# A decoder layer: row-tiled scores, unnormalised probabilities and packed denominators

### Which function is being tuned?

```python
# cross-attention, B=16, n=64, 32 heads of 8
q = rope((x @ Wq).reshape(b, n, 32, 8), pos)
k = rope((ctx @ Wk).reshape(b, n, 32, 8), pos)
v = (ctx @ Wv).reshape(b, n, 32, 8)
logits = einsum('bqhd,bkhd->bhqk', q, k) / sqrt(8)
w = softmax(logits, axis=-1)
attn = einsum('bhqk,bkhd->bqhd', w, v).reshape(b, n, 256)
x = layernorm(x + attn @ Wout + bout)
# experts
h = rmsnorm(x) * norm_w
topk_w, topk_ids = top_k(softmax(h @ router_w.T), 4)      # then normalised to sum 1
y = sum_k topk_w[k] * (silu(h @ w1g[e_k]) * (h @ w1u[e_k])) @ w2[e_k]
x = layernorm(x + y + (silu(h @ sg) * (h @ su)) @ sd)
```

### What does the change do?

The scores of a unit are made by two matmuls of 64 contraction rows each, on the upper and the lower rows of the array, into two banks with 256 columns used in each; the spread keys take half the room (12 experts are loaded after the loop instead of 22). The probabilities are not normalised: exponentials go straight to the transposes. Matmuls with a 0/1 matrix add the denominators of four units into 64 columns of the output bank; one reciprocal per tile is spread over the rows by a second 0/1 matmul and VectorE multiplies it in. The lags become 3 and 4 steps, and GpSimd has no work per unit but the sends, of which those of the first two pairs are placed at steps 23 to 38; of the 36 steps the last is step 35.

```diff
+    RT = 2
+    RP = PAIRS // RT
+    RROWS = P // RT
...
-        EARLY = E - -(-KC * PAIRS * T // WE)
+        EARLY = E - -(-(KC * RP * T + 256 + 512) // WE)
...
-        probs = [region_w[:, 512 * i:512 * i + 512] for i in range(4)] + [keep[:, :], r1(KC * PAIRS * T, 512)]
+        probs = [region_w[:, 512 * i:512 * i + 512] for i in range(4)]
         PROBS = len(probs)
+        in_tile = r1(KC * RP * T, 2 * 4 * 4 * HD)
+        head_row = in_tile.rearrange("p (l j m) -> p l j m", l=2, j=4)
+        row_heads = r1(KC * RP * T + 256, 4 * P).rearrange("p (j m) -> p j m", j=4)
+        den_inv = sb("den_inv", [P, S])
...
-        SUM_LAG, T_LAG, PV_LAG = 2, 5, 6
-
-
-
-
-        AT = dict(y=(16, 24, 32), add=(16, 24, 32), gains=(15, 23, 31), norm=(19, 27), turned=(20, 28),
-                  h_out=(20, 28), copies=(22, 30), scored=(22, 30), route=(22, 30), weigh=(23, 31),
-                  ranked=(26, 34), place=(25, 33))
+        T_LAG, PV_LAG = 3, 4
+        STEPS = UNITS + PV_LAG
+        out_at = lambda tile: PV_LAG + 4 * tile + 3
+
+        def after_pair(lag):
+            return tuple(out_at(2 * i + 1) + lag for i in range(PR))
+        AT = dict(y=after_pair(3), add=after_pair(3), gains=after_pair(4), norm=after_pair(6), turned=after_pair(7),
+                  h_out=after_pair(7), copies=after_pair(7), scored=after_pair(8), route=after_pair(8), weigh=after_pair(8),
+                  ranked=after_pair(11), place=after_pair(11),
+                  inverse=tuple(out_at(t) + 1 for t in range(TT)), spread=tuple(out_at(t) + 2 for t in range(TT)))
+        SENDS = {out_at(2 * i + 1) + 12 + n: (i, n) for i in range(PR - 2) for n in range(2 * TOP)}
...
+            def spread_inverse(tile):
+                acquire(pe, ("inv", tile))
+                pe.wait_ge(den_ready, tile + 1)
+                for j in range(4):
+                    at = KC * P + (j % KC) * P + (j // KC) * S
+                    ins = mm(ps(("inv", tile))[:, at:at + S], row_heads[:, j, :], den_inv[:, :], start=True, stop=True)
+                complete(ins, ("inv", tile))
+
             def projected(i):
-                pe.wait_ge(*READ[("O", 2 * i + 1)])
+                pe.wait_ge(*READ[("inv", 2 * i + 1)])
...
-                    ins = mm(ps(("S", s))[:, :].rearrange("p (r k) -> p r k", r=PAIRS), qpe[:, g, b].rearrange("p l s -> p (l s)"),
-                             kbd[:, g, :, b * S:(b + 1) * S], start=True, stop=True)
+                    for h in range(RT):
+                        rows = slice(RROWS * h, RROWS * (h + 1))
+                        ins = mm(scores(s)[:, h], qpe[rows, g, b].rearrange("p l s -> p (l s)"),
+                                 kbd[rows, g, :, b * S:(b + 1) * S], start=True, stop=True, tile_position=(RROWS * h, 0))
                     complete(ins, ("S", s))
...
-                            ins = mm(ps(("O", tile))[32 * k:32 * k + 32, at:at + S], vbd_m[:, u * BLK + k, l, :],
-                                     probs_T[u % 2][:, k * P + l * S:k * P + (l + 1) * S], start=(l == 0), stop=(l == 1),
-                                     tile_position=(0, 32 * k))
+                            mm(ps(("O", tile))[32 * k:32 * k + 32, at:at + S], vbd_m[:, u * BLK + k, l, :],
+                               probs_T[u % 2][:, k * P + l * S:k * P + (l + 1) * S], start=(u % 4 == 0 and l == 0), stop=False,
+                               tile_position=(0, 32 * k))
+                    for k in range(BLK):
+                        for l in range(2):
+                            ins = mm(ps(("O", tile))[32 * k:32 * k + 32, KC * P:KC * P + S], head_row[:, l, u % 4, :],
+                                     probs_T[u % 2][:, k * P + l * S:k * P + (l + 1) * S], start=False,
+                                     stop=(u % 4 == 3 and l == 1), tile_position=(0, 32 * k))
...
+            link(v.memset(in_tile, 0.0))
+            for half in range(2):
+                for l in range(2):
+                    for copy in range(2):
+                        first = 4 * 4 * HD * l + 2 * half + l + 16 * copy
+                        ins = v.memset(in_tile[64 * half:64 * half + 64, first:first + 3 * (4 * HD + 4) + 1:4 * HD + 4], 1.0)
+            ins.then_inc(head_rows, 1)
...
                 dve.wait_ge(*READ[("kT", i)])
-            for r in range(PAIRS):
+            dve.wait_ge(*READ[("q", LINEAR_UNITS - 1)])
+            for r in range(RP):
...
+            def inverse(tile):
+                dve.wait_ge(*READ[("O", tile)])
+                v.reciprocal(den_inv[:, :], ps(("O", tile))[:, KC * P:KC * P + S]).then_inc(den_ready, 1)
+            def divided(tile):
+                wait_full(dve, ("inv", tile))
+                half = oT[:, :, tile * P:(tile + 1) * P]
+                ins = v.tensor_tensor(half, ps(("inv", tile))[:, KC * P:2 * KC * P].rearrange("p (c t) -> p c t", c=KC), half, ALU.mult)
+                drained(ins, ("inv", tile), "V")
+            for s in range(STEPS):
                 if s < UNITS:
                     wait_full(dve, ("S", s))
-                    v.tensor_reduce(negmax[:, s % 4, :], grid(ps(("S", s))[:, :]), AX, ALU.max, negate=True).then_inc(scores_max, 1)
-                if 0 <= u < UNITS:
-                    dve.wait_ge(*READ[("S", u)])
-                    v.tensor_reduce(ssum[:, u % PROBS, ACT_PAIRS:], grid(probs[u % PROBS])[:, ACT_PAIRS:, :], AX, ALU.add)\
-                        .then_inc(sums_done, 1)
-                if s < UNITS:
+                    v.tensor_reduce(by_head(negmax[:, s % 4, :]), scores(s), AX, ALU.max, negate=True).then_inc(scores_max, 1)
                     dve.wait_ge(scores_max, s + 1)
                     if s >= PROBS:
                         dve.wait_ge(bank_full, FULL[("T", s - PROBS)])
-                    v.tensor_tensor(grid(probs[s % PROBS])[:, ACT_PAIRS:, :], grid(ps(("S", s))[:, :])[:, ACT_PAIRS:, :],
-                                    negmax[:, s % 4, ACT_PAIRS:].unsqueeze(2).to_broadcast([P, PAIRS - ACT_PAIRS, S]),
-                                    ALU.add).then_inc(shifted, 1)
-                if 0 <= u < UNITS:
-                    dve.wait_ge(sums_done, u + 1)
-                    v.reciprocal(sinv[:, u % PROBS, :], ssum[:, u % PROBS, :]).then_inc(rinv_ready, 1)
-                if POOL_UNITS <= u < UNITS:
-                    dve.wait_ge(rinv_ready, u + 1)
-                    v.tensor_tensor(grid(probs[u % PROBS]), grid(probs[u % PROBS]),
-                                    sinv[:, u % PROBS, :].unsqueeze(2).to_broadcast([P, PAIRS, S]), ALU.mult)\
-                        .then_inc(last_probs_ready, 1)
+                    ins = v.tensor_tensor(grid(probs[s % PROBS]), scores(s),
+                                          by_head(negmax[:, s % 4, :]).unsqueeze(3).to_broadcast([P, RT, RP, S]), ALU.add)
+                    drained(ins, ("S", s), "V")
+                for tile in due("inverse", s):
+                    inverse(tile)
+                for tile in due("spread", s):
+                    divided(tile)
...
-                    act.wait_ge(shifted, s + 1)
-                    for r in range(ACT_PAIRS):
-                        part = slice(r * S, (r + 1) * S)
-                        a.activation(probs[s % PROBS][:, part], ps(("S", s))[:, part], ACT.Exp, bias=negmax[:, s % 4, r:r + 1],
-                                     accum_out=ssum[:, s % PROBS, r:r + 1])
-                    rest = probs[s % PROBS][:, ACT_PAIRS * S:]
-                    drained(a.activation(rest, rest, ACT.Exp), ("S", s), "A")
+                    act.wait_ge(*READ[("S", s)])
+                    a.activation(probs[s % PROBS], probs[s % PROBS], ACT.Exp).then_inc(probs_ready, 1)
                 for i in due("weigh", s):
...
-            for u in range(UNITS):
-                if u < POOL_UNITS:
-                    pool.wait_ge(rinv_ready, u + 1)
-                    grid = probs[u % PROBS].rearrange("p (r k) -> p r k", r=PAIRS)
-                    g.tensor_tensor(grid, grid, sinv[:, u % PROBS, :].unsqueeze(2).to_broadcast([P, PAIRS, S]), ALU.mult)\
-                        .then_inc(probs_ready, 1)
-                for i in due("gains", u):
-                    gains(i)
-                    number_rows(i)
-                if u >= SEND_FROM:
-                    sort_rows(sent // TOP, (sent % TOP,))
-                    sent += 1
-            for n in range(sent, 2 * TOP * BESIDE):
-                if n == 2 * TOP * BESIDE - 1:
-                    gains(PR - 1)
-                    number_rows(PR - 1)
-                sort_rows(n // TOP, (n % TOP,))
-            for t in range(TT - 4, TT):
-                sort_rows(t)
+            for s in range(STEPS):
+                for i in due("gains", s):
+                    gains(i), number_rows(i)
+                if s in SENDS:
+                    send_row(*SENDS[s])
+            for s in range(STEPS, max(SENDS) + 1):
+                send_row(*SENDS[s])
+            for n in range(2 * TOP):
```

(111 more changed lines are left out.)

57 lines of the change are left out of this document (25 added, 32 removed).

### What does the profiler show before the change?

One profiled execution on the slowest core, in us unless ns is written; L12 is line 12 of the kernel. 1 busy time (PEld: TensorE's weight loads), 2 busy tenths in 40 slices (PEclk: granted clock), 3 DMA queues, 4 the chain that ended last, 5 costly groups with the idle time before them and its releaser, 6 DMA issues.

```text
span 321.0 us, 6381 instructions
## 1 busy us (share of the span) xinstructions
PE 270.3 (84%) x1759; PEld 195.9 (61%) x1760; DVE 219.0 (68%) x668; ACT 158.4 (49%) x502; POOL 171.9 (54%) x212
## 2 busy tenths in 40 slices
PE   4799998879999895979698599999999999990830
PEld 4654486725565563656246388888888888860620
DVE  1587498969989899896189236666666666660680
ACT  2412188688887864863240145555555555520040
POOL 8500004686556437777778116666665655662780
PEclk9999999999999999999799789999999999995785
DMA  8999990000000000299995515544444444302951
GB/s 228 331 348 285 195 173 7 0 0 3 0 4 2 2 0 16 63 358 329 279 329 206 146 41 144 153 134 130 134 130 116 139 137 116 82 0 95 354 166 43
DMA packets 41767, 43.48 MB, mean 135 GB/s; under 512 B 5475, under 2 KB 39567, under 8 KB 41744
## 3 DMA queue, kind: packets, MB, share of 16 engines
q1 hardware_dynamic: 37184, 34.75, 40.2%
q0 software_dynamic: 4560, 8.44, 7.9%
HBM read 29.47 MB, written 17.76 MB: 147 GB/s over the span
## 4 chain that ended last, share of the span: by engine, by line
PE 55%; DVE 18%; POOL 10%; issue 6%; DMA 5%; ACT 2%; SPq 1%; POOLq 0%; DVEq 0%
PE bank L707 18%; PE bank L721 9%; POOL sorted_rows L1322 8%; PE bank L604 6%; PE bank L694 4%; PE bank L497 4%; PE bank L615 2%; PE bank L545 2%; PE bank L714 2%; PE bank L634 2%; DVE negmax L953 2%; DMA region_q<-in_ctx_dram 2%; DVE ssum L956 2%; DVE big L860 2%; DVE res L1084 1%
## 5 line engine op out<-in xcount | busy, mean ns | idle before, releaser
L1355 POOL DMA_INDIRECT routed_rows<-region_w,dest x63 | 62.0, 984 | 51.9 <-issue 33.5
L707 PE MATMUL bank<-big,region_q 128*128 x252 | 66.5, 388 | 0.4 <-ACT region_q L1224 0.4
L707 PEld LDWEIGHTS bank<-big,region_q 128*128 128x128 f32 x252 | 48.7, 194 | 7.4 <-issue 0.8
L1224 ACT ACTIVATE region_q<-bank,nw 128x128 f32<-128x128 f32 x126 | 39.3, 364 | 14.3 <-PE bank L694 14.1
L1046 DVE TENSOR_TENSOR region_q<-bank,region_q 128x128 f32<-128x128 f32 x63 | 18.4, 291 | 38.3 <-ACT region_q L1228 38.3
L1228 ACT ACTIVATE region_q<-bank 128x128 f32<-128x128 f32 x63 | 17.5, 277 | 50.3 <-PE bank L707 50.3
L721 PE MATMUL bank<-big,region_q 128*128 x126 | 37.8, 382 | 0.0
L1322 POOL DMA_INDIRECT sorted_rows<-region_v,row_i x32 | 32.8, 1026 | 8.7 <-issue 8.7
L604 PE MATMUL bank<-big,region_q 128*128 128x512 f32 x64 | 35.4, 640 | 2.5 <-ACT region_w L1198 1.3
L1335 POOL TENSOR_TENSOR region_w<-region_w,sinv 128x512 f32<-128x512 f32 x20 | 20.9, 1043 | 19.9 <-DVE sinv L967 19.8
L1056 DVE TENSOR_SCALAR region_w<-bank,region_q 128x256 f32<-128x256 f32 x63 | 30.1, 477 | 0.0
(11 more groups left out here) (207 smaller groups left out, 540.9 us busy)
## 6 DMA issues: line engine op xcount, KB each, us to landing
big<-in_L_ffn_w_dram SPq DMA_DIRECT2D x6, 1408.0 KB, 19.4
region_q<-sorted_rows SPq DMA_DIRECT2D x63, 129.0 KB, 2.1
sorted_rows<-fill SPq DMA_DIRECT2D x1, 4128.0 KB, 32.6
big<-routed_rows SPq DMA_DIRECT2D x8, 512.0 KB, 7.3
big<-in_L_ffn_w_dram SPq DMA_DIRECT2D x3, 1280.0 KB, 12.5
res<-in_x_dram SPq DMA_DIRECT2D x2, 512.0 KB, 4.7
out_dram<-res SPq DMA_DIRECT2D x8, 128.0 KB, 2.1
routed_rows<-region_w,dest POOLq DMA_INDIRECT x63, 2.3
```

Of the source, the lines that this page charges most:

```text
L707: ins = mm(bank[2 + i % 2][:, 0:GU], xe_T[i % 2][:, c, :], big[:, c * GU:][:, bass.ds(at, GU)], start=(c == 0), stop=(c == KC - 1))
L1224: ins = a.activation(xe_T[i % 2][:, c, :], bank[i % 2][:, c * P:(c + 1) * P], ACT.Copy, scale=nw[:, c:c + 1])
L1355: g.indirect_dma_start(routed_rows[:, :], bass.IndirectOffsetOnAxis(ap=dest[:, i:i + 1], axis=0), y_e[i], None, bounds_check=last_row, oob ...
```

### What were the times without the change?

| | before |
|---|---|
| time, median of 3 | 326.11 us |
| span of the profiled execution | 321.0 us |
| PE busy | 270.3 us (84%) |
| DVE busy | 219.0 us (68%) |
| ACT busy | 158.4 us (49%) |
| POOL busy | 171.9 us (54%) |
| in 76 to 90 us of the span: PE, DVE, ACT, POOL busy | 14.00, 13.08, 12.68, 8.12 us |
| in 150 to 160 us of the span: PE, DVE, ACT, POOL busy | 7.00, 3.34, 2.38, 8.02 us |
| 32 sends on POOL, mean of one | 1,026 ns |

### What did the forecast say?

TensorE was taken to bound the attention loop, VectorE nearly as full. Terms of -2.7, -5, -4, +2 and +1 us were put as an expert stage some 11 us earlier, giving 315 us, between 308 and 323 us.

### Did it help?

Run time went up by 0.95%.

The kernel got about 1% slower: 327.28 us after (median of 20 runs, 325.74 to 330.80) against 324.67 us before (median of 20 runs, 321.76 to 326.56). The ratio is 1.0095 with a 95% interval of 1.0065 to 1.0124. The profiled execution of after is one of its longer ones (330.24 us, span 328.2 us, mean granted TensorE clock 0.937); ten of its 20 executions have a clock of 0.957 to 0.962 and spans of 323.7 to 324.5 us. The executions of the kernel before that were recorded beside the first four experiments have, at a clock of 0.955 to 0.957, spans of 319.7 to 322.2 us.

The account below looks back on a forecast made before the run.

Parts of the forecast that it names:

- TensorE bounds the loop: Attention loop, steady state: TensorE is the bound, with a unit every 1.88 us and VectorE nearly as full.
- Four key-spreading operations fewer ahead of the loop: Before the attention loop: four of eight key-spreading operations fall away from a 5.38 us group on the chain, -2.7 us.
- Scores 0.55 us a unit less: Attention loop: score halves on different array rows and banks run side by side, about 0.55 us less per unit.
- Denominators 0.4 us a unit more: Attention loop: denominators add as many small matmuls as the probability-value product has, +0.4 us per unit.
- The net: Attention loop: cheaper scores and added denominators together, -0.15 us for each of 32 units, -5 us.
- VectorE out of the way, and two steps less lag: Attention loop: VectorE loses a 0.54 us reduction per unit and a reciprocal; with two steps less lag, -4 us.
- Spreading, +2 us for eight tiles at 0.3 us: Attention loop, once per output tile: spreading the reciprocals costs eight times some 0.3 us, +2 us.
- 34.4 us from the last tile to the end of the shared FFN: After the loop: TensorE and the routing chain need 34.4 us from last tile copy to last shared-FFN addition anyway.
- the sends out of the way: After the loop: 16 sends move into the loop, so GpSimd's queue stops being the limit.
- 1 us for the inverse: After the attention loop: 1 us is added for the inverse.
- some 11 us earlier: Expert stage: starts some 11 us earlier than its first loads at 179.72 us, with nothing changed inside it.
- The strongest way to the other side: Attention loop: score halves run one behind the other, 2.25 us a step, about 330 us; slower was given 0.08.

Follow-up runs that it names:

- the first four experiments: Changed kernel with one edit each, ratios to the kernel before: one-column spreading 0.9967; denominators from one unit in four 1.0098; full-height scores 1.0278; spreading and placing moved 1.0036.
- the four other variants: Changed kernel with denominators from one unit in four (1.0098); full-height scores (1.0278); those fewer denominators plus moved order (0.9870); these two plus one-column spreading (0.9754).

### Why was the prediction wrong?

The forecast was 315 us, between 308 and 323 us; the changed kernel takes 327.28 us where the kernel before takes 324.67. The main cause: the change pays for its savings on VectorE, ScalarE and GpSimd with TensorE time, in the attention loop of 32 units where TensorE is the bound, and the forecast priced that time wrongly. The scores' slot fell from 0.96 to 0.64 us a unit, but the denominators (0.24 us) and slower transposes (0.05 us) took back nearly all of it, so that a unit comes every 1.84 us instead of 1.88; and the spreading of the reciprocals, forecast at 0.3 us, holds TensorE for another 0.98 us at each of eight tiles. With the spreading cut to one matmul of one column, three quarters of the denominator matmuls left out and two waits moved away, the kernel took 318.5 us, 3.4% below the changed kernel and 2.5% below the kernel before (it divides by wrong denominators, so it measures the cause and is no kernel to use). The row-tiled scores are a gain, and what was added on TensorE, with the two waits, is what consumed it.

Step by step:

- "TensorE bounds the loop" held. Making the score matmuls contract over all 128 rows again lengthened a unit from 1.84 to 2.12 us and the kernel by 6 us; leaving three quarters of the denominators out, once two waits were moved, shortened it by 5.4 us by the ratios and by 3.9 us in the loops of the two traces.
- Four key-spreading operations fewer ahead of the loop, forecast as 2.7 us: the first score matmul starts at 64.89 us instead of 65.77, 0.9 us. The chain there went over to TensorE, which then had the cross-attention's value projection (3.65 us of the chain) and the output projection of the linear attention (1.94 us) to finish.
- Scores 0.55 us a unit less, 17.6 us over the loop: measured 0.32 us, 10.2 us. The row tiles run side by side, but a 256-column pair of them is 1.5 times and not twice as fast as one 512-column matmul. The Trainium skill ("TensorE: Matmul & The Clock Gate", section "Why this matters for your kernels") says that matmuls in different row groups run concurrently and gives 3.07 times for four tiles of 512 columns; the trace agrees that they overlap, and shows the gain short of the number of tiles for two tiles of 256 columns as well. I had taken the record's 1.13 us for the scores' slot, where the start-to-start time was 0.96.
- Denominators 0.4 us a unit more: value product and denominators together grew from 0.38 to 0.62 us, 0.24 more, so this term was too high, and the transposes grew by 0.05 us, for which the forecast had no term (with the full-height scores they take 0.53 us as before). The net was forecast as -0.15 us a unit or -5 us; the start-to-start times show -0.04 us, about -1 us.
- VectorE out of the way, and two steps less lag, -4 us: this term stood on no sum, and TensorE's waits in the loop went from 8.9 to 6.5 us, -2.4 us. The old ones went, but two new ones came, 3.1 us for a bank from which rows were still being placed and 2.4 us for the reciprocals. Moving both in the order took some 2 us off the changed kernel (0.6%, with an interval that begins at 0) and left it level with the kernel before (ratio 1.0036, 0.9987 to 1.0086).
- Spreading, +2 us for eight tiles at 0.3 us: this step turned the sign. It measured 0.98 us a tile, 7.8 us in all and 5.8 us over the forecast, where scores and denominators together missed by about 4 us; cutting it to one column gave back 4 us of time. I had priced four small matmuls like the value product's, whose 16 records on 32-column tiles take 0.38 us; these are eight records on the full array, each with a 128x128 weight load of 0.19 us.
- 34.4 us from the last tile to the end of the shared FFN, and the sends out of the way: held. From the last tile's copy to the last addition of the shared FFN the changed kernel takes 34.3 us, and from the copy to the first expert rows 34.1 us, where it was 35.5. Fifteen sends start before the copy instead of eight, and GpSimd now stands idle for 3.9 us ahead of the last eight, but little time came from it, for the last pair's rows are placed at 174.2 us in the changed kernel and eight sends are always behind it. The 1.4 us gained there are about what norm and router of a third pair cost inside the loop.
- The sum itself: -2.7, -5, -4 and +2 us make -9.7 us, and with 1 us for the inverse -8.7 us; the forecast's "some 11 us earlier" does not follow from its terms, which give about 317 us. That is about 2 of the 12 us by which it missed.
- The strongest way to the other side, scores one behind the other, did not happen. Even the full-height scores, which do not run side by side, give a unit of 2.12 us and not the 2.25 us that the forecast had for this case. The result came out slower by another way: the added work.

The terms in the order of the text, with the measured sizes (-0.9, -1, -2.4 and 8 times 0.98 for the spreading) make +3.5 us, against a measured +2.6 us between the medians and 3.1 us by the ratio. The half clock (1.2 GHz) does not explain it: executions of the two kernels with nearly the same mean clock (0.957 to 0.962 after, 0.955 to 0.957 before) still have spans of 323.7 to 324.5 and 319.7 to 322.2 us, though the two were not timed together. It goes with the spread of the changed kernel's executions up to 330 us (clocks of 0.936 and 0.937), and with its trace differing by 7.2 us and not 3.

### What carries over to other kernels?

Before work is moved to another engine, add it up per step on the engine that bounds the loop, from start to start and not from record lengths; the idle engines' savings are worth only the waits that they caused. Price a matmul with few columns from one of the same weight shape: here one of a single column with 128x128 weights took 0.25 us, as each of the four of 64 columns did (0.98 us together). Look at what is done once a tile as closely as at what is done once a unit, and add the terms up again before the forecast is written. An experiment that takes work away from a loop with waits can show nothing: here part of the work turned into waits and part into a lower clock, and only the loop's time from start to start, with waits and clock beside it, told them apart.

### What did the runs show of the hardware?

- Leaving out 5.8 us of TensorE work (the denominators of 24 units) gave no time by itself and 5.4 us once two waits were moved. TensorE's waits in the loop rose by about 3 us both times (6.5 to 9.9 and 4.5 to 7.5 us). In the first case the clock was also at 0.57 and 0.58 from 112 to 116 us, right behind a stretch in which TensorE was busy for 0.42 of 2 us, and at half again from 143.0 to 146.4 us.
- The TensorE clock at the start of the loop differs from trace to trace: 0.57 from 65 to 77 us in the trace of the changed kernel, 0.86 with the spreading cut to one column or the two waits moved, whose instructions are the same up to there, and 1.00 in the kernel before and in the four other variants. TensorE waits in all of them for GpSimd just ahead of the loop (2.1 us in the kernel before, 1.6 us in the changed one) and for VectorE or ScalarE behind the first scores. Whether the change makes the fall more likely stays open.
- Two score matmuls of 64 rows and 256 columns on different rows of the array took 0.64 us, and two of 128 rows and 256 columns 0.97 us, as one of 512 columns did (0.96 us).
- A VectorE reciprocal of 128x64 elements out of PSUM took 0.56 us, more than the 0.42 us of a 128x256 product.
